# The attention stages of a graph network rebuilt: one logit sum in PSUM, turned one-hots from ScalarE, adds from PSUM

**Profiler page.** The page is one execution under the profiler, slowest core; times in us unless marked ns, Lnnn a source line. Parts: engine busy times, 40 slices in busy tenths (PEclk is TensorE's granted clock), DMA queues, the critical chain, the costliest instruction groups (busy, mean ns, idle before and its releaser), DMA issues. The chain is left out here.

```text
span 9498.4 us, 114156 instructions
## 1 busy us (share of the span) xinstructions
PE 6104.6 (64%) x21566; PEld 4098.9 (43%) x21567; DVE 4914.5 (52%) x10802; ACT 1810.3 (19%) x6018; POOL 4984.4 (52%) x4428
## 2 busy tenths in 40 slices
PE   4557787776777785745656678955555566666660
PEld 2245555544554553445555543423333344333430
DVE  4257677766777777753333332133333554444447
ACT  0223333312333331210000011100000122222221
POOL 0057777601777773025555510046666368888880
PEclk7667777668777777755555558976666788888875
DMA  1463333313333332121111123433333356666665
GB/s 28 146 176 106 103 103 107 97 29 129 106 102 103 106 106 61 59 68 24 24 23 24 24 52 120 136 99 89 90 90 89 99 57 68 68 69 68 68 68 168
DMA packets 556641, 796.06 MB, mean 84 GB/s; under 512 B 97181, under 2 KB 430798, under 8 KB 555215
## 3 DMA queue, kind: packets, MB, share of 16 engines
q0 software_dynamic: 271168, 487.56, 26.2%
q1 hardware_dynamic: 258318, 280.98, 9.7%
q10 hardware_dynamic: 27092, 26.85, 1.1%
HBM read 543.23 MB, written 251.81 MB: 84 GB/s over the span
## 5 line engine op out<-in xcount | busy, mean ns | idle before, releaser
L590 POOL DMA_INDIRECT at_x<-table,at_idx x1680 | 1955.6, 1164 | 643.1 <-issue 512.0
L2217 POOL DMA_INDIRECT acc<-sc_rows,sc_idx x832 | 1357.6, 1632 | 298.4 <-DMA acc<-sc_rows,sc_idx 180.5
L1621 POOL DMA_INDIRECT rel_x<-rel_table,rel_idx x840 | 796.4, 948 | 1154.8 <-DVE rel_x L1703 723.1
L1621 POOL DMA_INDIRECT conv_x<-conv_table,conv_idx x840 | 800.6, 953 | 1062.3 <-DVE conv_sums L1698 486.8
L662 PE MATMUL at_psO<-at_x,at_main 128*128 128x273 f32 x3328 | 1325.0, 548 | 3.8 <-issue 2.0
L1673 PE MATMUL rel_psO<-rel_x,rel_hot 128*128 128x257 f32 x1664 | 659.2, 541 | 597.2 <-issue 394.7
L720 ACT COPY at_sums<-at_psO 128x273 f32<-128x273 f32 x1664 | 632.4, 388 | 1789.6 <-PE at_psO L662 1087.3
L662 PEld LDWEIGHTS at_psO<-at_x,at_main 128*128 128x128 f32 x3328 | 802.3, 261 | 255.6 <-issue 62.8
L2257 PE MATMUL sc_psR<-gated,sc_pick 128*128 x1664 | 606.0, 462 | 443.4 <-ACTq L2295 440.4
L1673 PE MATMUL conv_psO<-conv_msg,conv_hot 128*128 128x64 f32 x1664 | 446.8, 433 | 575.7 <-issue 327.2
L1673 PEld LDWEIGHTS rel_psO<-rel_x,rel_hot 128*128 128x128 f32 x1664 | 380.6, 258 | 876.2 <-issue 542.7
(11 more groups left out here) (401 smaller groups left out, 9025.0 us busy)
## 6 DMA issues: line engine op xcount, KB each, us to landing
at_place<-places SPq DMA_DIRECT2D x212, 256.0 KB
rel_table<-rt_rows SPq DMA_DIRECT2D x50, 1024.0 KB
at_x<-table,at_idx POOLq DMA_INDIRECT x1680
acc<-zeros ACTq DMA_DIRECT2D x4, 6553.5 KB
la_t<-acc SPq DMA_DIRECT2D x40, 642.5 KB
conv_attr<-in_attr_T SPq DMA_DIRECT2D x840, 6.0 KB
conv_x<-conv_table,conv_idx POOLq DMA_INDIRECT x840
rel_x<-rel_table,rel_idx POOLq DMA_INDIRECT x840
```

The costliest lines, as they stand in the source:

```text
L590: pool.indirect_dma_start(x[b][:, j, 0:TABW], None, d.table[0:NR, :], bass.IndirectOffsetOnAxis(ap=idx[b][:, j:j + 1], axis=0)).then_inc(x ...
L1621: pool.indirect_dma_start(x[b][:, j, 0:WIDE], None, table, bass.IndirectOffsetOnAxis(ap=idx[b][:, j:j + 1], axis=0)).then_inc(x_ready[b], 16)
L2217: pool.indirect_dma_start(d.acc[k][0:NR + P, :], bass.IndirectOffsetOnAxis(ap=idx[b][:, j:j + 1], axis=0), rows[b % 2][:, j, :], None, com ...
```

**Timings so far.**

- median of 3 runs: 9478.24 us (9475.91 to 9519.06)
- profiled execution: 9500.05 us, span 9498.4 us
- mean granted TensorE clock: 0.711 of full speed
- TensorE matmuls busy: 6104.6 us, 64%
- VectorE busy: 4914.5 us, 52%
- GpSimd busy: 4984.4 us, 52%
- ScalarE busy: 1810.3 us, 19%
- first attention gather begins: 449.7 us
- last attention gather begins: 3671.2 us

**Computes.**

```python
def _gat_layer(x, src, dst, ea, et, Ws, Wd, a_s, a_d, We, ae, te, Wo, bo, b, lg, lb):
    N = x.shape[0]
    xs = (x @ Ws).reshape(N, H, C)
    xd = (x @ Wd).reshape(N, H, C)
    a_i = jnp.einsum('nhc,hc->nh', xd, a_s)
    a_j = jnp.einsum('nhc,hc->nh', xs, a_d)
    alpha = a_i[dst] + a_j[src]
    ef = (ea @ We).reshape(-1, H, C)
    alpha = alpha + jnp.einsum('ehc,hc->eh', ef, ae)
    tf = te[et].reshape(-1, H, C)
    alpha = alpha + jnp.einsum('ehc,hc->eh', tf, ae)
    alpha = jnp.where(alpha >= 0, alpha, NEG_SLOPE * alpha)
    m = jax.ops.segment_max(alpha, dst, num_segments=N)
    e = jnp.exp(alpha - m[dst])
    s = jax.ops.segment_sum(e, dst, num_segments=N)
    alpha = e / (s[dst] + 1e-16)
    msg = xs[src] * alpha[:, :, None]
    out = jax.ops.segment_sum(msg, dst, num_segments=N).reshape(N, D)
    ...
```

**Modification.** In the attention stages:

- The logit is summed in one PSUM tile by TensorE: edge terms through the identity, destination terms through the turned one-hots, source terms through the identity. ScalarE copies it to SBUF. VectorE's two adds for it are gone.
- The turned one-hot is made by ScalarE in two passes over 1024 elements, as relu(1 - |place - p|), instead of one comparison on VectorE.
- The flags of the scans are turned and scaled once, stored eight times over in device memory in the stage of the places, and loaded by group. One turn on TensorE and three small operations on VectorE go.
- VectorE adds the slot sums straight from PSUM. ScalarE copies only row 0 of each bank, which is stored for the carries. Four adds follow within the group's own period and four in the next.
- The exponentials are written twice by ScalarE, once to PSUM, where the scaling reads them; the ramp of the one-hot lies in PSUM too.
- TensorE runs a fill, a bf16 matmul of 512 columns on constants, ahead of each slot sum in the same bank, before it waits for the scaled rows.
- The index copies go from GpSimd to ScalarE, three groups ahead.
- The last turn is written out, so that nothing is gathered or loaded past the end; the same is done in the function that the convolution and the relations share.

The diff, cut to its core. Removed bodies stand in the listing above and are left out here, as are buffers and semaphores ("...").

```diff
+        def turns(eng, body, first=0):
+            for t in range(first):
+                for b in range(SETS):
+                    body(t * SETS + b, b, t)
+            with eng.Fori(first, NTURN - 1) as it:
+                for b in range(SETS):
+                    body(it * SETS + b, b, it)
+            for b in range(SETS):
+                body(NG - SETS + b, b, NTURN - 1)
...
                         pool.wait_ge(o_ready, (g - SETS + 1) * GROUP)
-                    nc.gpsimd.tensor_copy(idx[b][:], m.src_slot[:, bass.ds(g * GROUP, GROUP)]).then_inc(idx_ready, 1)
                     pool.wait_ge(idx_ready, g + 1)
...
+                    sp.wait_ge(mT_ready, g + 1)
+                    sp.dma_start(flag[b % 2][:, 0:P], d.flags[bass.ds(g * GROUP, GROUP), :, :].rearrange("s h p -> (s h) p")).then_inc(flag_ready[b % 2], 16)
+                def store_rows(g, b):
+                    sp.wait_ge(copied, g * GROUP + GROUP + BANKS)
+                    sp.dma_start(d.carry[bass.ds(g * GROUP, GROUP), :].rearrange("(o j) k -> o (j k)", o=1),
+                                 row0[b][:].rearrange("o j k -> o (j k)")).then_inc(row_stored[b], 16)
...
+                def logit_sums(g, b, turn):
                     pe.load(regs, m.nrow[0:1, bass.ds(g * GROUP, GROUP)])
                     ns = [pe.snap(r, min_val=0, max_val=NT - 1) for r in regs]
+                    pe.wait_ge(full_ready, g + 3)
                     pe.wait_ge(z_ready, g + 1)
...
+                    pe.wait_ge(terms_picked, g + 1)
+                    nc.tensor.matmul(psA[:], m.ident[:], slot_terms[b % 2][:], start=True, stop=False, skip_group_check=True)
                     for j in range(GROUP):
...
+                        nc.tensor.matmul(psA[:, j, :], fullT[:, j, :], m.a_ij[:, bass.ds(ns[j] * (2 * H) + H, H)], start=False, stop=False, skip_group_check=True)
+                    pe.wait_ge(x_ready[b], turn * (16 * GROUP) + 16 * GROUP)
+                    nc.tensor.matmul(psA[:], m.ident[:], x[b][:, :, D:D + H], start=False, stop=True, skip_group_check=True).then_inc(ai_ready, 1)
                 def turn_logits(g, b):
...
+                    pe.wait_ge(al_ready, g + 1)
+                    pe.wait_ge(mT_ready, g + 2)
+                    nc.tensor.matmul(psX[:], al[:].rearrange("p j h -> p (j h)"), m.ident[:], start=True, stop=True).then_inc(xT_ready, 1)
...
                 def slot_sums(g, b, j):
                     i = g * GROUP + j
+                    pe.wait_ge(acc_done, i + 1)
+                    nc.tensor.matmul(psO[j % BANKS][:], keep_w[:], keep_x[:], start=True, stop=True)
                     pe.wait_ge(rhs_ready, g * (GROUP // 2) + j // 2 + 1)
...
                     nc.tensor.matmul(psO[j % BANKS][:, 0:AGG], main[b % 2][:, j, :], x[b][:, j, 0:AGG], start=True, stop=True).then_inc(o_ready, 1)
...
+                logit_sums(0, 0, 0)
                 turn_logits(0, 0)
                 turn_max(0, 0)
...
+                def group(g, b, turn):
+                    g1, b1 = g + 1, (b + 1) % SETS
+                    if exists(g1):
+                        logit_sums(g1, b1, turn + 1 if b1 == 0 else turn)
+                    slot_sums(g, b, 0)
+                    slot_sums(g, b, 1)
+                    if exists(g1):
                         turn_logits(g1, b1)
...
+                    slot_sums(g, b, 2)
+                    slot_sums(g, b, 3)
+                    if exists(g1):
                         turn_max(g1, b1)
...
+                    for j in range(4, GROUP):
+                        slot_sums(g, b, j)
+                turns(pe, group)
...
+                def index(g, b, turn):
+                    act.wait_ge(x_ready[b], turn * (16 * GROUP))
+                    nc.scalar.copy(idx[b][:], m.src_slot[:, bass.ds(g * GROUP, GROUP)]).then_inc(idx_ready, 1)
...
+                def pick_terms(g, b, ts, js):
+                    for j in js:
+                        ins = nc.scalar.copy(slot_terms[b % 2][:, j, :], terms[:, bass.ds(ts[j] * H, H)])
+                    if js[-1] == GROUP - 1:
                         ins.then_inc(terms_picked, 1)
+                def onehotT(g, b, pair):
+                    act.wait_ge(loc_ready[b % 2], pair * 16 + 16)
+                    nc.scalar.activation(away[:], place[b % 2][:], ACT.Abs, bias=own[:, 0:1]).then_inc(away_ready, 1)
+                    act.wait_ge(away_ready, g + 1)
+                    if not (isinstance(g, int) and g == 0):
+                        act.wait_ge(ai_ready, g)
+                    nc.scalar.activation(fullT[:].rearrange("p j e -> p (j e)"), away[:], ACT.Relu, bias=m.ones[:, 0:1], scale=-1.0).then_inc(full_ready, 1)
+                def copy_logits(g, b):
+                    act.wait_ge(ai_ready, g + 1)
+                    if not (isinstance(g, int) and g == 0):
+                        act.wait_ge(al_ready, g)
+                    nc.scalar.copy(z[:], psA[:]).then_inc(z_ready, 1)
                 def exps(g, b):
                     act.wait_ge(shift_ready, g + 1)
+                    if not (isinstance(g, int) and g == 0):
+                        act.wait_ge(rhs_ready, g * (GROUP // 2))
+                    nc.scalar.activation(psE[:], shifted[:], ACT.Exp).then_inc(ex_ready, 1)
                     nc.scalar.activation(x[b][:, :, D:D + H], shifted[:], ACT.Exp).then_inc(ex_ready, 1)
...
+                    nc.scalar.copy(x[b][:, :, D + 2 * H:AGG], m.first[:, bass.ds(g * GROUP, GROUP)].unsqueeze(2)).then_inc(ex_ready, 1)
+                def copy_row(g, b, j):
+                    act.wait_ge(o_ready, g * GROUP + j + 1)
+                    nc.scalar.copy(row0[b % 2][:, j, :], psO[j % BANKS][0:1, 0:AGG]).then_inc(copied, 1)
+                act.wait_ge(zeroed, 1)
...
+                onehotT(0, 0, 0)
                 for g in range(2):
...
+                def group(g, b, turn):
+                    b1 = (b + 1) % SETS
+                    if exists(g + 2):
                         ts = tiles_of(g + 2)
...
+                        act.wait_ge(ai_ready, g + 1)
+                        pick_terms(g + 2, b + 2, ts, range(4))
+                    if exists(g + 1):
+                        copy_logits(g + 1, b1)
+                    if exists(g + 2):
+                        pick_terms(g + 2, b + 2, ts, range(4, GROUP))
+                        onehotT(g + 2, b + 2, turn * 2 + (b + 2) // 2)
+                    act.wait_ge(row_stored[b % 2], turn * 32 + (b // 2) * 16 + 16)
+                    for j in range(4):
+                        copy_row(g, b, j)
+                    if exists(g + SETS):
+                        index(g + SETS, b, turn + 1)
+                    copy_row(g, b, 4)
+                    copy_row(g, b, 5)
+                    if exists(g + 1):
+                        exps(g + 1, b1)
+                    copy_row(g, b, 6)
+                    copy_row(g, b, 7)
+                turns(act, group)
...
                 def onehot(g, b):
                     at = bass.ds(g * GROUP, GROUP)
-                    nc.vector.tensor_tensor(main[b % 2][:], m.iota[:, 0:P].unsqueeze(1).to_broadcast([P, GROUP, P]),
+                    nc.vector.tensor_tensor(main[b % 2][:], psI.unsqueeze(1).to_broadcast([P, GROUP, P]),
                                             m.loc_m[:, at].unsqueeze(2).to_broadcast([P, GROUP, P]), ALU.is_equal)
...
+                def leaky(g, b):
                     dve.wait_ge(z_ready, g + 2)
...
+                    if not (isinstance(g, int) and g == 0):
+                        dve.wait_ge(xT_ready, g)
+                        dve.wait_ge(shift_ready, g)
                     nc.vector.scalar_tensor_tensor(out=al[:], in0=z[:], scalar=NEG_SLOPE, in1=z[:], op0=ALU.mult, op1=ALU.max).then_inc(al_ready, 1)
...
+                def scans(g, b, pair):
...
+                    dve.wait_ge(flag_ready[b % 2], pair * 16 + 16)
+                    if not (isinstance(g, int) and g == 0):
+                        dve.wait_ge(m_ready, g)
+                    mT_ch.link(nc.vector.tensor_tensor_scan(fwd[:], flag[b % 2][:, 0:P], psX[:], -BIG, ALU.add, ALU.max))
+                    nc.vector.tensor_tensor_scan(mx[:, ::-1], flag[b % 2][:, P:0:-1], fwd[:, ::-1], -BIG, ALU.add, ALU.max).then_inc(mT_ready, 1)
+                    mT_ch.close()
                 def shifts(g, b):
                     dve.wait_ge(m_ready, g + 1)
...
+                    if not (isinstance(g, int) and g == 0):
+                        dve.wait_ge(ex_ready, 3 * g)
+                    nc.vector.tensor_tensor(shifted[:], al[:], psM, ALU.subtract).then_inc(shift_ready, 1)
+                    nc.vector.tensor_tensor(x[b][:, :, D + H:D + 2 * H], psM, m.first[:, bass.ds(g * GROUP, GROUP)].unsqueeze(2).to_broadcast([P, GROUP, H]), ALU.mult).then_inc(cols_ready, 1)
...
                 def messages(g, b, j):
                     if j == 0:
-                        dve.wait_ge(ex_ready, g + 1)
+                        dve.wait_ge(ex_ready, 3 * g + 3)
```

(116 more changed lines are left out.)

192 lines of the change are left out of this document (48 added, 144 removed).

**Predicted.** GpSimd was taken to set the pace in attention, 13.07 us a group; 11.1 us was forecast, 10.0 us of gathers plus some for handoffs. 208 x 1.97 = 410 us less, 15 for flags: 9478 - 410 + 15 = 9083 us, between 8910 and 9330.

**After the run.** Slower: a run takes 5.3% more time than it did.

The changed kernel takes 9997.94 us (median of 9 runs, 9962.74 to 10039.38) where the kernel before takes 9493.29 us in the same comparison: ratio 1.0533, 95% interval 1.0511 to 1.0556. It is slower by 5.3%, about 505 us.

What follows compares the result with a forecast made beforehand.

Steps and rivals of the forecast that it cites:

- the forecast gain of 4.2%: Whole kernel: attention groups shortened to 11.1 us save 410 us, storing flags adds 15, giving about 9083 us; faster 0.89.
- The step that failed: Attention stages: GpSimd's 10.0 us a group set against VectorE, ScalarE and TensorE work, then 11.1 us taken with handoffs.
- handoffs around the banks: Attention stages: handoffs between three engines around four banks cost some of the rest; 11.1 us a group taken.
- 948 forecast: Attention gathers: fall from 1131 to 948 ns, as in the relation stage, where the one-hot reads its ramp from PSUM.
- VectorE is busy 8.1 us a group (7.4): Attention stages: VectorE falls from 9.3 to about 7.4 us a group as turned one-hots and some five small operations go.
- ScalarE 7.0 (7.2): Attention stages: ScalarE rises from 4.3 to about 7.2 us a group; row copies cost what full copies did.
- one-hot passes: ScalarE in attention: two passes over 1024 elements, an estimated 0.84 us each.
- granted clock: TensorE in attention: fills lift the clock from 0.73 towards full, keeping TensorE near 10 us a group.
- some 10 were forecast: TensorE in attention: 10.1 us a group, plus 2 to 4 at clock 0.73; near 10 if fills lift the clock.
- GpSimd's relief: Attention: GpSimd sets the pace; without its index copy (0.41 us), 0.6 us idling and slow gathers, a group needs 10.0 us.
- The fear named in the prediction: Attention: fills leave the clock where it is, TensorE needs 14 us a group, kernel takes about 9690 us; slower 0.08.
- Storing the flags: Once per kernel: storing eight copies of the flags costs some 15 us.

**Why the prediction was wrong.**

The prediction was 9083 us, 4.2% faster; the kernel is 5.3% slower.

**The main cause of the loss: the PSUM banks are held until VectorE's add.** Before, ScalarE's copy freed a bank and VectorE added a group later, off the round. In the change each slot sum waits for VectorE's add of the slot four places earlier (and that add for ScalarE's copy of row 0), and those adds stand in one row with VectorE's waits for TensorE's turns of the logits and the maxima. So TensorE waits for VectorE and VectorE for TensorE within every group: VectorE idles 7.3 us of 15.4 a group, 3.8 of 13.1 before. With whole sums copied to SBUF again the kernel took 1.0095 of the time before; with the same copies but the banks still held until the add, 1.0416; with the whole change, 1.0533. The held banks are thus 3.2 of the 5.3 points, and TensorE's wait ahead of the fill, which needs the bank, moves with them: 1.1, 3.1 and 3.2 us a group. Freeing the banks only takes the loss away; the forecast gain of 4.2% isn't there either, as the group then takes 13.1 us and not 11.1.

**The step that failed.** The prediction summed what each engine has to do and let the fullest one set the pace, 10 us a group, with some 1 us for handoffs around the banks. The loads were about right. Gathers take 957 ns (948 forecast), VectorE is busy 8.1 us a group (7.4), ScalarE 7.0 (7.2), though each of its two one-hot passes takes 1147 ns and not 840, and the granted clock rose from 0.73 to 0.80. TensorE is busy 11.6 us a group where some 10 were forecast. But no engine is full in the changed kernel: a group of 15.4 us is 3.8 us longer than the busiest engine's work, and the handoffs were priced at 1 us. Even with the banks free after ScalarE's copy it is 2.6 us longer (13.1 against TensorE's 10.5).

**GpSimd's relief brought no gain.** GpSimd was taken for the pace of the kernel before because it was occupied for 478 of 500 us. With only its relief applied to the kernel before (index copies on ScalarE, the ramp of the one-hot in PSUM) the kernel got slower, 9774.48 us and ratio 1.0277: GpSimd then idled 102 of 500 us on TensorE's sums. So relieving GpSimd by itself leads to a kernel that something else paces. That GpSimd never set the pace before isn't shown, since the same edit lowered the granted clock in the stretch from 0.73 to 0.68 and made VectorE wait 1.2 us a group longer for the turned logits.

**The fear named in the prediction was the wrong one.** It was that the fills leave the clock low and TensorE sets 14 us a group. They lifted the clock, from 0.64 to 0.80 of 2.4 GHz in the stretch, and cost 1.7 points even so: without them the kernel took 9872.1 us, ratio 1.0359.

**Smaller parts.** Making the turned one-hots on VectorE again gave ratio 1.0477, 0.6 points below the change, with intervals that touch. Putting the add of slot 3, which frees the bank of slot 7, ahead of the wait for the maxima gave 1.0393, 1.4 points below it. Moving other work into the wait ahead of the scans gave 1.0532, nothing: the wait moved to the adds. The parts overlap: 3.2, 1.7, 1.4 and 0.6 are more than the 5.3 points in all. Storing the flags costs 14.4 us, as forecast (15).

**What stays open.** TensorE's turns of the logits and the maxima (matmuls by the identity) that start within a burst of gathers are often seen late, that is, their semaphore moves over 1 us after their start: 84% in the changed kernel, 69% with copied sums and held banks, 22% with copied sums and free banks, 18% before (of the turns whose semaphore's move is in the trace). The share goes roughly with the time of the kernel, but what delays them isn't settled, nor whether it is a cause or follows from how bursts and turns fall together. With rows of 8 values instead of 264 it stayed (86%), and with small pauses between gathers too (81%). Nor is it settled why relieving GpSimd alone makes the kernel before slower; there the late share rose from 18 to some 35 to 40%.

**What to carry to other kernels.**

Adding straight from PSUM seems to save a copy, but it ties the release of the bank to the engine that adds. Here it saved almost nothing: ScalarE's copy of row 0 takes 373 ns and that of the whole sum 388, and VectorE's add 435 ns from PSUM and 447 from SBUF. If the engine that adds also waits for TensorE within the same group, the copy by an idle engine is what kept the two apart; here it was worth 3.2 points. An engine that is occupied for 96% of the time isn't yet shown to be the bound: ask what it would wait for if it were faster, and try its relief alone before building on it. When a change turns three engines' rows into one round, count the handoffs of the round, and read what one costs from when the next engine starts, not from the recorded end of a matmul.

**What the runs showed of the hardware that was not expected.**

- A matmul's semaphore can move long after the recorded end: up to 7.0 us from the start of a 64x64 turn, against 0.3 to 0.4 us outside of gather bursts. VectorE's next instruction starts 0.12 us after the move in the latest of them, so the move is when the result is seen. In the changed kernel 162 of 275 late turns were seen 1.5 to 2 us after GpSimd's last gather of the burst had ended.
- The gathers took 1131 ns where VectorE's adds, scalings and one-hots read two operands from SBUF, 1075 with only the one-hot's ramp in PSUM, 1002 with the scaling's factors there too and the adds from SBUF, and 957 ns where each of the three had one operand in PSUM. The Trainium skill, SBUF — State Buffer, section "SBUF: two separate sides", says that a VectorE operation with two SBUF inputs and a GpSimd operation that reads SBUF exclude each other on a shared port pair; these rows agree.
- Neither the bytes moved nor an unbroken row of gathers explains the late completions: their share stayed at 86% with 22 GB/s moved instead of 90, and at 81% with a short pause behind every second gather.
